# A four-layer graph and expert network: edge tables in their own tiles and banks, first loads split, and a new order of the engines' work

### What does this kernel compute?

```python
x = x + _L0_gnn_ref(_layernorm(x), adj, ...)   # attention over the graph's nodes
x = x + _L0_ffn_ref(_layernorm(x), ...)        # 8 experts, hidden 512, relu
x = x + _L1_gnn_ref(_layernorm(x), adj, ...)   # 2 graph convolutions, then LSTMs over windows of 1 to 4 nodes
x = x + _L1_ffn_ref(_layernorm(x), ...)        # 8 experts, hidden 128, gelu
x = x + _L2_gnn_ref(_layernorm(x), ..., adj, src, dst)   # attention over 256 edges
x = x + _L2_ffn_ref(_layernorm(x), ...)        # 16 experts, hidden 256, relu, layer norm behind
x = x + _L3_gnn_ref(_layernorm(x), ..., adj)   # diagonal, upper and lower part of adj
x = x + _L3_ffn_ref(_layernorm(x), ...)        # 8 experts, hidden 256, gelu

def _L0_ffn_ref(x, Wg, bg, W1, b1, W2, b2):    # the others are alike
    gate_scores = jnp.einsum('bsd,ed->bse', x, Wg) + bg
    topk_scores, topk_idx = jax.lax.top_k(gate_scores, K)
    topk_probs = jax.nn.softmax(topk_scores, axis=-1)
    combine = jnp.sum(topk_probs[..., None] * jax.nn.one_hot(topk_idx, E, dtype=x.dtype), axis=-2)
    out = jnp.zeros_like(x)
    for e in range(E):
        h = jax.nn.relu(jnp.einsum('bsd,hd->bsh', x, W1[e]) + b1[e])
        y = jnp.einsum('bsh,dh->bsd', h, W2[e]) + b2[e]
        out = out + combine[..., e:e + 1] * y
    return out

def _L2_gnn_ref(H, W_lin, W_val, a, W_out, A0, src, dst):
    ...
    e = jnp.einsum('behd,hd->beh', jax.nn.leaky_relu(Xq[:, src] + Xq[:, dst], LRELU_SLOPE), a)
    e = e + jnp.log(A0[src, dst] + EPS)[None, :, None]
    # softmax over the edges of one src, weighted sum of the values at dst, then W_out
```

### Which lines change?

Edge tables: their work tiles now lie where the high half of the `mid` weights goes later, and they use two banks (the two `down` banks, one shared with the tables of layer one); before, they used the second half's. The second half's first norm no longer waits for them. Constants: x of the second half is loaded before the first experts' weights; the first constants come in two transfers (ident, b_lin first); eps and minus_half are set on the chip by GpSimd, and an Exp is run on ScalarE at the start. Order: YIELD has an entry for each side, layer and stage, DELAY one for most rows, HOP is 0.4 instead of 0.35. The list of 101 preferences is cut here.

```diff
-FIRST_COLUMNS = ([(name, P) for name in ("ident", "adj", "adj_t", "att_w", "att_b")] +
-                 [("minus_half", GB), ("eps", GB), ("b_lin", 1), ("own", 1), ("a", 1), ("head_of", HEADS),
+FIRST_COLUMNS = ([("ident", P), ("b_lin", 1)] + [(name, P) for name in ("att_w", "att_b", "adj", "adj_t")] +
+                 [("minus_half", GB), ("eps", GB), ("own", 1), ("a", 1), ("head_of", HEADS),
...
+N_EARLIEST = 2 * P + 1
...
 class Setup(Stage):
-    ticks = 1
-    COSTS = ("G2.4",)
+    ticks = 2
+    COSTS = ("G.6 a1.4", "G.9")
...
+    def act(self, act, t):
+        if t == 0:
+            act.wait_ge(self.set, 2)
+            act.activation(self.primed[:, :], self.eps[:, 0:1], ACT.Exp)
...
+        if t == 0:
+            pool.memset(self.minus_half[:, :], -0.5).then_inc(self.set, 1)
+            pool.memset(self.eps[:, :], EPS).then_inc(self.set, 1)
+            pool.memset(self.ones[:, :], 1.0).then_inc(self.set, 1)
+        if t == 1:
+            pool.wait_ge(self.constants_loaded, 16)
...
 class LayerOneTables(Stage):
     def needs(self, t):
-        return [(self.chip.setup, 0)] if t == 0 else []
+        return [(self.tables, 10)] if t == 0 else []
...
 class Weights:
+        with ExitStack() as first:
+            self.early = [first.enter_context(chip.nc.sbuf_tensor(f"{name}_early{n}", [P, COLS], F32)) for n in range(early)]
         self.low = chip.keep.enter_context(chip.nc.sbuf_tensor(f"{name}_low", [P, columns], F32R, side="right"))
         self.high = chip.sb(f"{name}_high", [P, columns], F32R)
...
 class Split(Stage):
     def act(self, act, t):
+        if t == 0 and self.tables:
+            act.wait_ge(self.tables.logged, 1)
...
 class Down(Part):
-            before += [(mix.biases, mix.biases.ticks - 1), (mix.chip.layer_one, mix.chip.layer_one.ticks - 1)]
+            before += [(mix.biases, mix.biases.ticks - 1), (mix.chip.layer_one, mix.chip.layer_one.ticks - 1) if mix.g else
+                       (mix.chip.edges, mix.chip.edges.ticks - 1)]
...
 class EdgeTables(Stage):
-        b0, b1, b2 = side.banks
-        self.keys, self.sorted, self.ends_turned, self.last_turned = b0.fill(), b1.fill(), b2.fill(), b0.fill()
+        one, other = chip.layer_one.bank, Bank(chip.nc, chip.keep, "edge_tables_bank", chip.down[0])
+        self.keys, self.sorted, self.ends_turned, self.last_turned = one.fill(), other.fill(), one.fill(), other.fill()
...
-HOP = 0.35
+HOP = 0.4
-YIELD = {"chains": [[0.15, 0.5], [-0.1, 0.0], [-0.25, -0.45], [-0.35, -0.3]],
-         "mixtures": [[0.25, -0.2], [-0.1, 0.0], [0.1, -0.3], [0.0, 0.25]],
-         "tables": 0.95, "biases": 1.35, "splits": [1.45, 1.45, 1.0, -0.05], "stages": {"Up": 0.0, "Down": 0.1, "Spread": -0.1, "Hid": 0.0, "Scale": 0.0, "High": 0.0, "Low": -0.1, "Norm": -0.6, "Routing": 0.0, "Attention": -0.1, "Lstm": 0.0, "Edges": 0.2, "Hops": -0.7, "Convolutions": 0.45, "Tail": -0.1, "AddHidden": 0.25}}
-DELAY = {"layer_one": 17.0, "tables": 0, "split2": 5.0, "split3": 64.0, "second": 24.0}
+YIELD = {"biases.OutputBiases": 1.09, "chain00.Attention": -0.129, "chain00.Norm": -1.105,
...
+         "split2.Split": 1.952, "split3.Split": -0.021, "tables.EdgeTables": 0.438}
+DELAY = {"chain01": 33.22, "chain10": 16.52, "chain11": 0.91, "chain20": 0.08, "chain30": 3.85, "chain31": 0.01,
+         "mix00": 66.05, "mix01": 93.27, "mix10": 22.98, "mix11": 179.95, "mix20": 190.43, "mix21": 160.29,
+         "mix30": 28.88, "setup": 40.65, "layer_one": 16.5, "tables": 0.55, "split0": 37.55, "biases": 52.35,
+         "split1": 12.22, "hop_parts": 42.19, "split2": 8.46, "split3": 79.04}
...
-                rank = start + row.yields + YIELD["stages"].get(type(stage).__name__, 0.0)
+                rank = start + YIELD.get(f"{row.name}.{type(stage).__name__}", 0.0)
...
-        before = [[(x_loaded[0], 16), (setup.constants_loaded, 16)],
-                  [(x_loaded[1], 16), (setup.constants_loaded, 16), (tables.logged, 1)]]
+        before = [[(x_loaded[0], 16)], [(x_loaded[1], 16)]]
-        ends = [(setup, 0), (tables, tables.ticks - 1)]
+        ends = [(setup, 0), (setup, 0)]
...
-            Row([tables], (setup, 0), DELAY["tables"], yields=YIELD["tables"]),
+            Row("tables", [tables], (setup, 1)),
-            Row([lstm_split, splits[1]], (first.up, 0), gap=1.5, yields=YIELD["splits"][1]),
+            Row("split1", [lstm_split, splits[1]], [(first.up, 0), (tables, tables.ticks - 1)]),
...
-                sp.dma_start(chip.constants[:, 0:N_FIRST], ins["constants"][:, 0:N_FIRST])\
+                sp.dma_start(chip.constants[:, 0:N_EARLIEST], ins["constants"][:, 0:N_EARLIEST])\
+                    .then_inc(setup.earliest_loaded, 16)
+                sp.dma_start(chip.constants[:, N_EARLIEST:N_FIRST], ins["constants"][:, N_EARLIEST:N_FIRST])\
                     .then_inc(setup.constants_loaded, 16)
...
+                sp.dma_start(chip.group(1), ins["x"][:, COLS:2 * COLS]).then_inc(x_loaded[1], 16)
                 load(big, ins["experts0"], splits[0])
-                sp.dma_start(chip.group(1), ins["x"][:, COLS:2 * COLS]).then_inc(x_loaded[1], 16)
```

More of the change, by code:

```diff
@@ L249 @@
 class Setup(Stage):
-    ticks = 1
-    COSTS = ("G2.4",)
+    ticks = 2
+    COSTS = ("G.6 a1.4", "G.9")
     def __init__(self, chip):
         self.chip = chip
+        self.earliest_loaded = chip.sem("earliest_constants_loaded")
         self.constants_loaded = chip.sem("constants_loaded")
+        self.eps, self.minus_half = chip.sb("norm_eps", [P, GB]), chip.sb("norm_minus_half", [P, GB])
+        self.primed = chip.sb("primed", [P, 1])
         self.set = chip.sem("setup_set")
@@ L261, in __init__ @@
         chip.setup = self
+    def act(self, act, t):
+        if t == 0:
+            act.wait_ge(self.set, 2)
+            act.activation(self.primed[:, :], self.eps[:, 0:1], ACT.Exp)
     def pool(self, pool, t):
         chip = self.chip
[L265 to L270, removed]
+        if t == 0:
[4 more added lines that the diff above has]
+            pool.wait_ge(self.constants_loaded, 16)
+            pool.tensor_copy(chip.ident_r[:, :], chip.const("ident")).then_inc(self.identities, 1)
+            pool.tensor_scalar(chip.selector[:, :], chip.const("selector"), 0.0, None, ALU.mult).then_inc(self.identities, 1)
+            pool.tensor_copy(chip.lstm_selector[:, :], chip.const("selector"))\
+                .then_inc(self.identities, 1)
 class LayerOneTables(Stage):
@@ L282, in __init__ @@
         self.ready = chip.sem("layer_one_ready")
-        bank = Bank(chip.nc, chip.keep, "layer_one_bank", chip.down[1])
-        self.sums, self.rows_turned = bank.fill(), bank.fill()
+        self.bank = Bank(chip.nc, chip.keep, "tables_bank", chip.down[1])
         self.bias = chip.sb("lstm_bias", [P, 4 * SKIPS])
@@ L292, in __init__, with follow @@
         chip.layer_one = self
+    def follow(self, tables):
+        self.tables = tables
+        self.sums, self.rows_turned = self.bank.fill(), self.bank.fill()
     def needs(self, t):
-        return [(self.chip.setup, 0)] if t == 0 else []
+        return [(self.tables, 10)] if t == 0 else []
     def pe(self, pe, t):
@@ L300, in pe @@
             pe.wait_ge(chip.setup.constants_loaded, 16)
-            pe.wait_ge(chip.setup.set, 1)
+            pe.wait_ge(chip.setup.set, 3)
             self.sums.wait_free(pe)
@@ L387, with __init__ @@
 class Weights:
-    def __init__(self, chip, name, columns, pieces):
+    def __init__(self, chip, name, columns, pieces, early=0):
         with chip.nc.sbuf_tensor(f"{name}_raw", [P, columns], F32, side="right") as raw:
             self.raw = raw
+        with ExitStack() as first:
+            self.early = [first.enter_context(chip.nc.sbuf_tensor(f"{name}_early{n}", [P, COLS], F32)) for n in range(early)]
         self.low = chip.keep.enter_context(chip.nc.sbuf_tensor(f"{name}_low", [P, columns], F32R, side="right"))
@@ L506, in pool @@
             pool.wait_ge(self.stats_step, self.n * 2 + 2)
-            pool.tensor_tensor(side.var_eps[:, :], side.means[:, :, 1], chip.const("eps"), ALU.add)\
+            if self.n == 0:
+                pool.wait_ge(chip.setup.set, 2)
+            pool.tensor_tensor(side.var_eps[:, :], side.means[:, :, 1], chip.setup.eps[:, :], ALU.add)\
                 .then_inc(self.rstd_step, 1)
             pool.wait_ge(self.rstd_step, self.n * 3 + 1)
-            pool.tensor_tensor(side.rstd[:, :], side.var_eps[:, :], chip.const("minus_half"), ALU.pow)\
+            pool.tensor_tensor(side.rstd[:, :], side.var_eps[:, :], chip.setup.minus_half[:, :], ALU.pow)\
                 .then_inc(self.rstd_step, 1)
@@ L558, in pe @@
         if t == 0:
+            pe.wait_ge(chip.setup.earliest_loaded, 16)
             turn(pe, chip, self.turned, self.side.xn, self.norm)
@@ L588, in act @@
         if t == 3:
+            act.wait_ge(self.chip.setup.earliest_loaded, 16)
             self.projected.wait_filled(act)
@@ L607, in dve @@
         if t == 5:
```

(51 more changed lines are left out.)

11 lines of the change are left out of this document (6 added, 5 removed), and 22 rows, old and new, of the table YIELD.

### What does the profiler show before the change?

The page is one execution under the profiler, slowest core; times in us unless marked ns, Lnnn a source line. Parts: engine busy times, 40 slices in busy tenths (PEclk is TensorE's granted clock), DMA queues, the critical chain, the costliest instruction groups (busy, mean ns, idle before and its releaser), DMA issues.

```text
span 527.1 us, 8648 instructions; the slowest of 8 cores (519.7 to 527.1 us)
## 1 busy us (share of the span) xinstructions
PE 447.8 (85%) x2041; PEld 352.9 (67%) x2041; DVE 352.9 (67%) x881; ACT 354.6 (67%) x692; POOL 188.0 (36%) x186
## 2 busy tenths in 40 slices
PE   3648999477799996987898999999849999979896
PEld 3436778366688884766777767788636788748674
DVE  2787867844686786655545777866576876686773
ACT  2455888655868785776525588777735888856874
POOL 3254464411133343155101051544452344443242
PEclk9976999968989998996779899999969999999999
DMA  8940000000000005300000050000000000000000
GB/s 232 330 149 2 1 2 1 1 0 1 2 1 1 1 1 208 112 1 1 2 0 1 5 157 2 0 2 1 1 0 2 1 2 2 0 0 2 2 21 20
DMA packets 2785, 16.72 MB, mean 32 GB/s; under 512 B 305, under 2 KB 305, under 8 KB 1074
## 3 DMA queue, kind: packets, MB, share of 16 engines
q1 hardware_dynamic: 2738, 16.18, 9.6%
HBM read 15.65 MB, written 0.52 MB: 31 GB/s over the span
## 4 chain that ended last, share of the span: by engine, by line
PE 66%; DVE 12%; issue 9%; ACT 8%; POOL 2%; DMA 1%; DVEq 0%; POOLq 0%; ACTq 0%; SPq 0%
PE group_psum L888 7%; PE group_psum L1036 6%; PE group_psum L889 6%; PE group_psum L890 6%; PE group_psum L1038 6%; PE group_psum L1037 6%; PE group_psum L1273 4%; PE group_psum L917 3%; PE group_psum L1293 2%; DVE group_work L961 2%; PE group_psum L1279 2%; PE group_psum L531 2%; PE group_psum L1861 1%; PE group_psum L683 1%; PE group_psum L1266 1%
## 5 line engine op out<-in xcount | busy, mean ns | idle before, releaser
L994 POOL TENSOR_TENSOR group_hid_low<-group_work,group_hid_high 128x512 fp32r<-128x512 f32 x88 | 117.9, 1341 | 186.1 <-ACT group_hid_high L977 186.0
L961 DVE TENSOR_TENSOR group_work<-group_work,group_psum 128x512 f32<-128x512 f32 x176 | 117.0, 684 | 43.5 <-PE group_psum L917 22.4
L943 ACT ACTIVATE group_work<-group_psum,constants 128x512 f32<-128x512 f32 x176 | 119.2, 686 | 37.2 <-PE group_psum L1038 21.7
L977 ACT ACTIVATE group_hid_high<-group_work 128x512 fp32r<-128x512 f32 x176 | 108.1, 627 | 30.0 <-DVE group_work L961 29.2
L994 DVE TENSOR_TENSOR group_hid_low<-group_work,group_hid_high 128x512 fp32r<-128x512 f32 x88 | 65.5, 747 | 19.4 <-ACT group_hid_high L977 19.2
L888 PE MATMUL group_psum<-tokens_high,big_high 128*128 128x512 f32 x128 | 54.4, 425 | 2.3 <-ACT group_work L943 2.2
L1036 PE MATMUL group_psum<-group_hid_high,big_high 128*128 128x512 f32 x128 | 52.6, 411 | 3.7 <-DVE group_hid_low L994 3.0
L889 PE MATMUL group_psum<-tokens_low,big_high 128*128 128x512 f32 x128 | 52.7, 412 | 0.0
L890 PE MATMUL group_psum<-tokens_high,big_low 128*128 128x512 f32 x128 | 52.3, 409 | 0.0
L1038 PE MATMUL group_psum<-group_hid_high,big_low 128*128 128x512 f32 x128 | 50.8, 397 | 0.0
L1037 PE MATMUL group_psum<-group_hid_low,big_high 128*128 128x512 f32 x128 | 50.6, 395 | 0.0
(11 more groups left out here) (279 smaller groups left out, 901.5 us busy)
## 6 DMA issues: line engine op xcount, KB each, us to landing
big_raw<-in_experts SPq DMA_DIRECT2D x8, 1024.0 KB, 12.0
mid_raw<-in_lstm SPq DMA_DIRECT2D x2, 1024.0 KB, 23.0
mid_raw<-in_experts SPq DMA_DIRECT2D x2, 1024.0 KB, 8.2
small_raw<-in_experts SPq DMA_DIRECT2D x1, 1024.0 KB, 26.1
constants<-in_constants SPq DMA_DIRECT2D x1, 972.5 KB, 7.7
x_all<-in_x SPq DMA_DIRECT2D x2, 256.0 KB, 11.5
out<-x_all SPq DMA_DIRECT2D x2, 256.0 KB, 2.0
constants<-in_constants SPq DMA_DIRECT2D x1, 487.5 KB, 4.6
```

Of the source, the lines that this page charges most:

```text
L943: act.activation(mix.hidden(k), mix.side.up[k % mix.UPS][:, :], mix.layer.act, bias=self.chip.const(f"b1_{mix.layer.n}")[:, k:k + 1]).then ...
L961: dve.tensor_tensor(mix.hidden(k), mix.hidden(k), mix.side.spread[:, :], ALU.mult).then_inc(mix.scaled_ready, 1)
L977: act.activation(mix.halves(k)[0], mix.hidden(k), ACT.Copy).then_inc(mix.high_ready, 1)
L994: return engine.tensor_tensor(low, mix.hidden(k), high.bitcast(F32), ALU.subtract)
```

### How long did it take before?

| | before |
|---|---|
| time, median of 3 (us) | 532.5 (531.22 to 533.25) |
| profiled execution: time, span of its slowest core (us) | 528.85, 527.1 |
| spans of the 8 cores (us) | 519.7 to 527.1 |
| granted TensorE clock, 8 cores | 0.913 to 0.932 |
| TensorE busy | 447.8 us (85%) |
| VectorE busy | 352.9 us (67%) |
| ScalarE busy | 354.6 us (67%) |
| GpSimd busy | 188.0 us (36%) |
| chain that ended last, shares | TensorE 66%, VectorE 12%, issue 9%, ScalarE 8% |

### Faster or slower?

The kernel now needs 3.7% less time.

The changed kernel takes 512.85 us (median of 4 runs, 512.13 to 513.02) against 532.35 us for the kernel before (531.22 to 533.25): a ratio of 0.9632, with a 95% interval of 0.9611 to 0.9653, or 19.5 us less. The profiled execution has a span of 511.3 us on its slowest core and 505.7 to 511.3 on all eight; the granted clocks are 0.921 to 0.946.

The account below looks back on a forecast made before the run. The prediction took TensorE, where it is fed, and its 79 us of waits to bound the kernel. From 532.5 us it took 6.5 us at the front and 7 us for the order: 519 us, between 507 and 530.

Parts of the forecast that it names:

- the two terms of the sum: 6.5 us for an earlier first expert matmul at the front, 7 us for idle TensorE time filled after the first 60 us.
- TensorE's waits bound the kernel: Whole kernel: TensorE is busy 447.8 of 527.1 us, the other 79 us are waits; the change removes no matmul.
- tiles, banks and loads give 6.5 us at the front: Front: earlier norm and turn, about 5 us, and table steps off VectorE, 1 to 2 us; first expert matmul near 36.5.
- The two gains of the turn: First norm: starts some 2 us earlier, and its turning matmuls precede the tables' 3.5 us of matmuls; together about 5 us.
- a new order fills idle TensorE time: After the first 60 us: preferences per stage fill 7 of 55 idle us; 12 of these lie from 100 to 140 us.
- The way to the other side: Every engine's order: some eight stalls of 2 us from steps placed too early, 535 us; chance of slower by over 0.5%: 0.11.

### Why was the prediction right in the whole and wrong at the front?

The measured time, 512.85 us, lies in the range of 507 to 530 that was given, 6 us under the forecast of 519; the gain is 19.5 us where 13.5 were forecast. One of the two terms of the sum, 6.5 us, measured nothing, and the other, 7 us, measured about 19. That the sum came as near as it did is partly luck, since the two errors have opposite signs.

*That TensorE's waits bound the kernel, and that no matmul goes away:* right. Both kernels have 2041 matmuls, and the gain is 10 us less idle time and 5.8 us less busy time, between spans of 527.1 and 511.3.

*That tiles, banks and loads give 6.5 us at the front* (the norm 2 us earlier, the tables' 3.5 us of matmuls out of its way, 1 to 2 us on VectorE): this step failed. With these parts alone, in the order of before, the kernel took 530.05 us against 530.35 (ratio 0.999, 0.997 to 1.001). Four things were read wrongly:

- The statistics did start earlier (4.16 us against 6.20 on the profiled core), but three small steps on constants stand ahead of the norm's scale on GpSimd and wait for a transfer that lands at 7.8 us, so that the scale started at 9.43 us against 8.12 on this core and, over the eight cores, at 8.1 to 9.4 against 7.9 to 9.6.
- The tables' matmuls stayed ahead of the norm's turning matmuls (12.88 us against 12.46 on this core; 11.5 to 12.8 against 12.2 to 13.9 over the eight): freeing a step of a wait does not move it in the engine's order.
- The two gains of the turn would not have added up. Before, the norm's last step on ScalarE ended at 11.49 us, 1 us ahead of the turn. With the tables' matmuls gone the turn could have come 1 us earlier, and with the norm 2 us earlier as well, 3 us, where the sum took 5.
- The tables' last step stood at 37.6 us before, long ahead of the second half's norm at 64.3, which the order held back; in the changed kernel they stand at 40.7 and 45.1. So tiles of their own set nothing free in either order. Nor were the tables moved aside on VectorE: in the changed kernel seven of their steps still stand there from 25.0 to 30.1 us, ahead of the first graph layer's addition to x.

The first expert matmul stood at 39.63 us before (the forecast took 42.97, the first one on the chain of waits, for it) and stands at 42.79 after, where 36.5 was forecast. It is the new order that sets it back: with the order alone it came at 41.9 to 44.2 us over the eight cores, with tiles, banks and loads alone at 39.8 to 41.2. The cause in the trace is two more weight splits on ScalarE, for which a VectorE step waits that stands ahead of the addition to x (31.72 us against 28.93).

*That a new order fills idle TensorE time, above all from 100 to 140 us, for 7 us:* the mechanism was right, its size was not. With the new order alone the kernel took 511.38 us against 530.35 (ratio 0.9642, 0.9612 to 0.9672). So the main cause of the measured outcome is the order, all of it: about 19 us. From 100 to 140 us TensorE is busy 38.3 us at a clock of 1.00, against 27.9 at 0.79, since the second half's attention ends at 82 us and not at 111 and the two mixtures of layer 0 meet. The forecast left three things out. A second hole of the same kind, 8.7 us idle from 360 to 400 us, is closed too (40.0 of 40 us busy); it is the larger part of the 14.9 us of idle time that go behind 320 us. Fuller stretches run at a higher clock, which is the 5.8 us of busy time. And there is a loss, 16.6 us more idle time between 140 and 320 us, where the two halves' LSTMs now run abreast. The forecast had also put the waits mainly at the front and at 100 to 140 us; these two hold 36 of the 79 us.

*The way to the other side* (steps placed too early stall what is behind them, 535 us): it did not decide this kernel. One such stall is in it, the addition to x above, 2 to 3 us late behind weight splits. How much an order can cost is larger than was allowed: four orders near the two measured ones, each a change of one number or of one block of preferences, were all slower than the kernel before. They took 538.14, 558.19, 551.34 and 538.1 us, ratios of 1.014, 1.052, 1.038 and 1.013. In their traces the time goes in stretches where expert work is missing beside the chains; whether single steps placed too early are behind it was not traced.

What part of the order brings the gain has no single answer. The second half's first chain started early closes the hole at 100 us, but alone, in the kernel before, it costs 7.8 us (538.14 against 530.35). The new preferences without it cost 28 us (558.19 against 530.35). With the early chain kept, old preferences in the last layer alone cost 25 us against the changed kernel (538.1 against 512.85), as one half then runs its last 59 us alone. The traces say where the early chain pays and where it is paid for: alone in the kernel before, it brings 38.4 us of idle time between 140 and 360 us, and in the changed kernel there are 36.5 us there, against 21.8 before. What sets the changed kernel apart is the rest: behind 360 us it has 6.7 us idle, and the kernel with only the early chain 18.2.

That the order is the cause is shown. That the gain needs both the early overlap and the later layers' order is shown as well, as it is lost when either is put back. How the 19 us divide between them was not measured, since each of these edits also moves which half leads in the layers behind it. That the middle loses by the LSTMs abreast is read from the traces and was not run by itself.

### What carries over to other kernels?

In this kernel, where each engine runs its steps in a written order, moving data, banks and waits gained nothing (ratio 0.999) while the order kept the steps where they were. So look up what stands ahead of a freed step on every engine it passes, GpSimd too, and whether two gains that you add lie one behind the other or side by side. With two staggered halves, look for every hole where both are in short chained work at once (here at 100 and at 360 us), for the stretch where one half is alone at the end, and for what closing one does to the other. Change the order as a whole and time it: a single part of a good order, taken by itself, was here slower than the old order. Read times of the first microseconds on all cores, as the first transfers land up to 2 us apart.

### What did the runs show of the hardware?

TensorE's clock moves with the order. The stretches with short, waiting matmuls are the ones with low clocks: 0.79 from 100 to 140 us before, 0.74 there in the new order with the second half's first chain started late (against 1.00 in the changed kernel), and 0.70 from 240 to 360 us in that late order. Before, the same expert matmul of 128x512 (L888 with the `big` weights, 128 times) takes 387 ns at the least and 776 ns at the most. The busy share alone does not tell the clock: from 240 to 280 us before, TensorE is busy for 34.6 of 40 us at 0.70. The same 2041 matmuls were busy for 442.0 us in the changed kernel, 447.8 before and 464.9 in the late order, at granted clocks of 0.930, 0.915 and 0.877 on the profiled core of each: an order that waits is paid twice, once as idle time and once in the matmuls.

The Trainium skill, page "TensorE: Matmul & The Clock Gate", section "What's actually happening", says the same of the mechanism: "the default state is throttled, and activity releases the throttle". This trace agrees, with 0.79 where TensorE was busy for 27.9 of 40 us and 1.00 where it was busy for 38.3.

A mixture that runs alone does not quite fill TensorE: 20.0 of 21.4 us at a clock of 1.00 at the end of the kernel before, and 32.5 of 37.1 us at 0.82 with old preferences in the last layer, against 40.0 of 40 us at 1.00 where two mixtures run side by side in the changed kernel.

The times of the first transfers differ from core to core: the 487.5 KB of first constants let GpSimd start at 6.0 to 7.8 us over the eight cores of the kernel before.

An Exp run early on ScalarE moved a table load of 1.28 us from 7.64 us, ahead of the norm's negated means, to 1.28 us, where nothing waits. It brought nothing either: before, GpSimd's scale ended at 9.34 us and the negated means at 9.14, so the scale was already the later input of the step behind them.
